# Score maxima by 32 queries of 4 heads, attention results turned by VectorE, single tiles at the start

### What does this kernel compute?

```python
def block(x, Wq, Wk, Wv, Wo, W, disha):
    h = layernorm(x)
    q, k, v = heads(h @ Wq.T, 16), heads(h @ Wk.T, 4), heads(h @ Wv.T, 4)
    k, v = repeat(k, 4), repeat(v, 4)
    p = softmax(einsum('bhqd,bhkd->bhqk', q, k) * 16 ** -0.5 + causal)
    x = x + layernorm(merge(einsum('bhqk,bhkd->bhqd', p, v)) @ Wo.T)
    f = einsum('bsd,od->bso', x, W)
    pooled = x.reshape(*x.shape[:-1], 4, 64).sum(axis=-2)
    return x + layernorm(f + pooled @ disha)
```

### Which lines change?

A maximum instruction now covers 32 queries of 4 heads on the 128 partitions in place of 128 queries of one head, so that it needs keys only up to the end of its 32 queries. Its width is 128 * qt + 32 * (j + 1) keys for block j, where it was 128 * (qt + 1); there are 128 of them as before, over 34,816 columns in place of 40,960. QS is laid out so that the weights of such a matmul are one column in 8 (one in 16 in the parts of two tiles), and the score matmul reads runs of 4 columns. The maxima reach QS from the split tile by four DMAs for each unit, in pieces of 8 numbers, without a turn. The attention result is turned from PSUM by VectorE in blocks of 32 by 32, normed in SBUF, and turned back by VectorE. The first two tiles are parts of their own, GpSimd computes every low part, VectorE applies LN2 and finishes the output of every unit, and all places and banks are new.

```diff
+PART_TILES = [(0, (0,)), (0, (1,)), (0, (2, 3)), (1, (0, 1)), (1, (2, 3))]
...
-    HEADS_OF = [4, 2, 1, 1]
-    MAX_TILES = [(u, TH * m + s) for u in range(UNITS) for s in range(0, TH, HEADS_OF[UNIT_AT[u][1]])
-                 for m in range(2)]
+    BLOCKS = {0: [(0, 1, 2, 3)], 1: [(0, 1), (2, 3)], 2: [(j,) for j in range(NB)], 3: [(j,) for j in range(NB)]}
+    MAX_ITEMS = [(u, r, i, js) for u in range(UNITS) for i in range(TG) for js in BLOCKS[UNIT_AT[u][1]] for r in range(2)]
...
+        def queries(tile):
+            j = PART_OF_TILE[tile]
+            at0 = TG * NB * (tile - NT * PART_TILES[j][0] - PART_TILES[j][1][0])
+            return QS[:, QS_AT[j]:QS_AT[j + 1]].rearrange("p (m c) -> p m c", m=P), at0
...
-                sp.wait_ge(mT_ready, u + 1)
-                sp.dma_start(QS[MAX_ROW:P:MAX_STEP, b, :, P * qt:P * (qt + 1)].bitcast(F32),
-                             mT_sb[:, u, :]).then_inc(m_stacked[u], 16)
+                sp.wait_ge(m_split, u + 1)
+                for n in range(2 * P // TILE):
+                    row = MAX_ROW + MAX_STEP * n
+                    sp.dma_start(of_unit[row:row + 1, :, at0:at0 + w].bitcast(F32),
+                                 msplit[:, u, w * n:w * (n + 1)]).then_inc(m_stacked[u], 16)
...
-                    last = nc.tensor.matmul(bank("max", n)[:, w * i:w * (i + 1)],
-                                            QS[row:row + TILE, b, s, P * qt:P * (qt + 1)],
-                                            KS[row:row + TILE, b, s % TG, 0:w], start=True, stop=True,
-                                            skip_group_check=True)
+                        w = P * qt + QB * (js[k] + 1)
+                        last = nc.tensor.matmul(bank("max", item)[:, at0[item]:at0[item] + w],
+                                                of_unit[TILE * r:TILE * (r + 1), :, col0 + NB * i + js[k]],
+                                                KS[TILE * r:TILE * (r + 1), b, i, 0:w], start=True, stop=True,
+                                                skip_group_check=True)
...
-                nc.tensor.matmul(bank("s", s)[:].rearrange("p (h q) -> p h q", h=HG),
-                                 KS[row:row + TILE, b, i, P * kt:P * (kt + 1)],
-                                 QS[row:row + TILE, b, i:TH:TG, P * qt:P * (qt + 1)],
+                nc.tensor.matmul(bank("s", s)[:].rearrange("p (m j) -> p m j", j=NB),
+                                 KS[TILE * r:TILE * (r + 1), b, i, P * kt:P * (kt + 1)],
+                                 of_unit[TILE * r:TILE * (r + 1), :, col0 + NB * i:col0 + NB * (i + 1)],
...
+            def turn_o(u):
+                dve.wait_ge(pv_done, FIRST[u + 1] // KVH)
+                if u >= 2:
+                    dve.wait_ge(o_normed, u - 1)
+                nc.vector.transpose(o_turned[:, u % 2].rearrange("p (b h) r -> p h b r", h=HG),
+                                    bank("pv", u)[:].rearrange("p (h q b) -> p h b q", h=HG, b=NB)
+                                    ).then_inc(o_turned_done, 1)
...
+            def turn_back(u):
+                dve.wait_ge(o_normed, u + 1)
+                if u >= KEEP:
+                    dve.wait_ge(y_in_psum, u - KEEP + 1)
+                nc.vector.transpose(oT[:, u % KEEP].rearrange("p c (b q) -> p b c q", b=NB),
+                                    o_sb[:, u % 2].rearrange("p (b c h) d -> p b c (h d)", b=NB, c=NC)
+                                    ).then_inc(oT_ready, 1)
```

More of the change, by code:

```diff
@@ L30 @@
[L30 to L36, removed]
@@ L45 @@
[L45 to L51, removed]
@@ L65 @@
[L65 to L72, removed]
+    "triangles": {0: -996},
+    "zero_q": {0: -999},
@@ new lines @@
+    "ln1_stats": {0: -998, 1: -997, 2: -994, 3: -989, 4: 1},
+    "ln1_apply": {0: -995, 1: -993, 2: -992, 3: -990},
+    "sum_wf": {0: -991},
+    "wo_rows": {0: -988},
+    "wf_rows": {0: -987},
+    "wf_columns": {0: 4302},
+    "turn_o": {0: 2901, 1: 4601, 2: 6001, 3: 7002, 4: 8701, 5: 8704, 6: 8710, 7: 8712},
+    "invert_z": {0: 3001, 1: 6002, 2: 6701, 3: 8101, 4: 8703, 5: 8706, 6: 8711, 7: 8715},
+    "norm_o": {0: 3201, 1: 6301, 2: 7001, 3: 8201, 4: 8705, 5: 8708, 6: 8713, 7: 8717},
+    "turn_back": {0: 3301, 1: 6702, 2: 7003, 3: 8401, 4: 8707, 5: 8709, 6: 8714, 7: 8719},
@@ L81 @@
[L81 to L87, removed]
+    "ones_v": {0: -999},
@@ L88 @@
+    "ln1_rstd": {0: -997, 1: -994, 2: -993, 3: -987, 4: -984},
+    "neg_mean": {0: -998, 1: -977, 2: 1, 3: 201, 4: 801},
+    "ln1_apply": {4: -986, 5: -985, 6: -980, 7: -979},
+    "low_k": {0: -991, 1: -989, 2: -982, 3: 303, 4: 306},
+    "low_q": {0: -992, 1: -988, 2: -983, 3: 305, 4: 701},
+    "ones_k": {0: -996, 1: 304},
+    "zero_q": {4: -995, 5: -990, 6: -978, 7: 301},
+    "split_m": {0: -981, 1: -976, 2: 302, 3: 902, 4: 1501, 5: 1902, 6: 1905, 7: 2301},
[3 rows of a table added]
 }
 SP_AT = {
-    "stack_high_k": dict(enumerate([0, 4, 5, 8], 0)),
@@ L91 @@
[L91 to L97, removed]
+    "stack_high_k": {0: 0, 1: 4, 2: 9, 3: 16, 4: 19},
+    "stack_low_k": {0: 2, 1: 5, 2: 11, 3: 17, 4: 20},
@@ L133, in sandwich_kernel @@
     NEG = -3.0e38
+    QB = 32
+    NB = P // QB
+    NTB = S // QB
     TILE = 64
@@ L141, in sandwich_kernel @@
     MAX_ROW, MAX_STEP = len(Q_PART), TILE // 2
-    TH = H // 2
     TG = KVH // 2
     RING = 24
-    ZERO_STEPS = 4
-    ZERO_HEADS = TH // ZERO_STEPS
     KEEP = 4
-    LOAD_AT = [(b, t) for b in range(B) for t in range(NT)]
-    PART_AT = [(b, half) for b in range(B) for half in range(HALVES)]
     UNIT_AT = UNIT_ORDER
-    ROWS_OF = [LOAD_AT.index(unit) for unit in UNIT_AT]
-    PART_OF = [rows // 2 for rows in ROWS_OF]
+    ROWS_OF = [NT * b + qt for b, qt in UNIT_AT]
+    PARTS = len(PART_TILES)
+    PART_W = [P * len(tiles) for _, tiles in PART_TILES]
+    PART_OF_TILE = {NT * b + t: j for j, (b, tiles) in enumerate(PART_TILES) for t in tiles}
+    PART_OF = [PART_OF_TILE[rows] for rows in ROWS_OF]
     GROUPS = [0, 2, 1, 3]
@@ L159, in sandwich_kernel, with has, nth @@
     FIRST = [TILES.index((u, GROUPS[0], UNIT_AT[u][1])) for u in range(UNITS)] + [len(TILES)]
-    HEADS_OF = [4, 2, 1, 1]
-    MAX_TILES = [(u, TH * m + s) for u in range(UNITS) for s in range(0, TH, HEADS_OF[UNIT_AT[u][1]])
-                 for m in range(2)]
-    MAX_DONE = [sum(HEADS_OF[UNIT_AT[u][1]] for u, _ in MAX_TILES[:n + 1]) for n in range(len(MAX_TILES))]
-    NEED = [[2 * b + half for half in range(qt // 2 + 1)] for b, qt in UNIT_AT]
-    NEW_PARTS = [[j for j in NEED[u] if not any(j in NEED[v] for v in range(u))] for u in range(UNITS)]
[L169 to L174, removed]
+    MASKED = [s for s, (u, g, kt) in enumerate(TILES) if kt == UNIT_AT[u][1]]
+    BLOCKS = {0: [(0, 1, 2, 3)], 1: [(0, 1), (2, 3)], 2: [(j,) for j in range(NB)], 3: [(j,) for j in range(NB)]}
+    MAX_ITEMS = [(u, r, i, js) for u in range(UNITS) for i in range(TG) for js in BLOCKS[UNIT_AT[u][1]] for r in range(2)]
+    MAX_STEPS = []
+    for n in range(0, len(MAX_ITEMS), 2):
+        MAX_STEPS += [(n, n + 1)] if len(MAX_ITEMS[n][3]) > 1 else [(n,), (n + 1,)]
+    MAX_DONE = [sum(len(js) for _, _, _, js in MAX_ITEMS[:n + 1]) for n in range(len(MAX_ITEMS))]
+    NEED = [sorted({PART_OF_TILE[NT * b + t] for t in range(qt + 1)}) for b, qt in UNIT_AT]
+    NEW_PARTS = [[j for j in NEED[u] if not any(j in NEED[v] for v in range(u))] for u in range(UNITS)]
+    PE_STEPS = ["max_tile", "pv", "transpose_x", "project_kv", "project_q", "turn_v", "wf_means",
+                "out_project", "turn_x2", "ffn"]
     def at(table, step, place):
         return [i for i, p in table.get(step, {}).items() if p == place]
+    def has(table, step, i):
+        return i in table.get(step, {})
+    def nth(table, step, i):
+        return sorted(table[step]).index(i) + 1
     def places(table, main):
@@ L293, in sandwich_kernel @@
         const_ready = sem("const_ready")
+        tri_ready = sem("tri_ready")
+        causal_ready = sem("causal_ready")
         k_ones_ready = [sem(f"k_ones_ready{b}") for b in range(B)]
         v_ones_ready = sem("v_ones_ready")
-        q_zeroed = [sem(f"q_zeroed{b}") for b in range(B)]
-        split_zeroed = sem("split_zeroed")
+        q_zeroed = [sem(f"q_zeroed{j}") for j in range(PARTS)]
         wfsum_ready = sem("wfsum_ready")
@@ L348, in sandwich_kernel, with ln1_at @@
         x2T_ready = sem("x2T_ready")
+        x2T_by_dve = sem("x2T_by_dve")
         f_in_psum = sem("f_in_psum")
         f_scaled = sem("f_scaled")
+        out_pooled = sem("out_pooled")
         out_ready = sem("out_ready")
-        last_oT_ready = sem("last_oT_ready")
-        last_x2T_ready = sem("last_x2T_ready")
-        last_out_ready = sem("last_out_ready")
         out_stored = sem("out_stored")
+        def ln1_at(j):
+            b, tiles = PART_TILES[j]
+            return NT * b + tiles[0], len(tiles)
@@ L357, in load_x @@
+        QS_AT = [sum(PART_W[:j]) * HG * TG for j in range(PARTS + 1)]
         def load_x(queue, i):
```

(178 more changed lines are left out.)

496 lines of the change are left out of this document (226 added, 270 removed), and 21 rows, old and new, of tables (ACT_AT, PE_AT, POOL_AT).

### What does the profiler show before the change?

One profiled execution on the slowest core, in us unless ns is written; L12 is line 12 of the kernel. 1 busy time (PEld: TensorE's weight loads), 2 busy tenths in 40 slices (PEclk: granted clock), 3 DMA queues, 4 the chain that ended last, 5 costly groups with the idle time before them and its releaser, 6 DMA issues.

```text
span 103.3 us, 2221 instructions; the slowest of 8 cores (103.0 to 103.3 us)
## 1 busy us (share of the span) xinstructions
PE 94.5 (91%) x595; PEld 55.7 (54%) x595; DVE 77.9 (75%) x328; ACT 77.1 (75%) x186; POOL 63.2 (61%) x133
## 2 busy tenths in 40 slices
PE   4989698997999999999999899999999999999910
PEld 1338477973745735663457433644453646688800
DVE  3367999999799999999998668987982220458571
ACT  3952435262958859999899899999998999688810
POOL 7765989992678379435883217510741849268870
PEclk9999999999999999999999999999999999999995
DMA  2978466343154800200000000000000110000232
GB/s 52 296 188 253 113 190 217 100 128 79 25 202 125 294 6 3 102 6 6 0 0 0 4 9 0 3 0 6 0 10 6 57 51 0 0 0 13 69 127 102
DMA packets 8219, 7.34 MB, mean 71 GB/s; under 512 B 784, under 2 KB 7952, under 8 KB 8208
## 3 DMA queue, kind: packets, MB, share of 16 engines
q1 hardware_dynamic: 7920, 6.95, 22.2%
q10 hardware_dynamic: 288, 0.26, 0.8%
HBM read 2.10 MB, written 1.05 MB: 30 GB/s over the span
## 4 chain that ended last, share of the span: by engine, by line
PE 61%; DMA 10%; ACT 8%; SPq 6%; issue 5%; POOL 3%; DVE 2%; POOLq 1%; ACTq 0%
PE ps_bank L632 16%; PE ps_bank L616 11%; PE ps_bank L598 9%; DMA dish_sb<-dish 6%; PE ps_bank L659 6%; PE ps_bank L677 4%; ACT PT L772 4%; ACT ln_squares L791 4%; PE ps_bank L641 4%; SPq L359 3%; DMA QS<-q_split 2%; DMA KS<-k_split 2%; PE ps_bank L649 2%; POOL ln_rstd L1033 2%; PE ps_bank L551 2%
## 5 line engine op out<-in xcount | busy, mean ns | idle before, releaser
L902 DVE CUSTOM_DVE_ANT_0 masked_scores<-ps_bank,causal 128x128 bf16<-128x128 f32 (+3 forms) x128 | 54.0, 486 | 4.3 <-PE ps_bank L598 4.2
L772 ACT ACTIVATE PT<-ps_bank 128x512 f32<-128x512 f32 x80 | 42.2, 606 | 2.2 <-PE ps_bank L616 1.7
L1102 POOL TENSOR_SCALAR_AFFINE_SELECT PT<-PT 128x512 f32<-128x512 f32 x32 | 19.6, 634 | 12.7 <-ACT PT L772 12.6
L598 PE MATMUL ps_bank<-KS,QS 64*128 64x128 f32 (+3 forms) x128 | 22.3, 353 | 1.0 <-DMA KS<-k_split 0.7
L616 PE MATMUL ps_bank<-QS,KS 64*128 64x512 f32 x80 | 20.8, 434 | 0.0
L632 PE MATMUL ps_bank<-PT,V 128*32 128x512 f32 x160 | 20.3, 601 | 0.1
L598 PEld LDWEIGHTS ps_bank<-KS,QS 64*128 64x128 f32 x128 | 13.3, 185 | 8.9 <-DVE m_raw L902 3.3
L616 PEld LDWEIGHTS ps_bank<-QS,KS 64*128 64x128 f32 x80 | 10.5, 184 | 6.0 <-DVE m_raw L902 1.9
L1033 POOL TENSOR_TENSOR ln_rstd<-ln_veps,powexp 128x1 f32<-128x1 f32 (+1 forms) x20 | 11.8, 590 | 1.7 <-POOL ln_veps L1039 0.2
L902 DVE DVE_READ_ACCUMULATOR2_ANT m_raw<- 128x1 f32 x128 | 10.6, 82 | 0.0
L911 DVE RECIPROCAL rz<-ps_bank 128x16 f32<-128x16 f32 x8 | 2.0, 255 | 9.5 <-PE ps_bank L641 9.5
(11 more groups left out here) (84 smaller groups left out, 129.1 us busy)
## 6 DMA issues: line engine op xcount, KB each, us to landing
QS<-q_split SPq DMA_DIRECT2D x9, 256.0 KB, 2.6
block_out<-xhat SPq DMA_DIRECT2D x8, 128.0 KB, 1.9
x_sb<-x SPq DMA_DIRECT2D x7, 128.0 KB, 5.0
KS<-k_split SPq DMA_DIRECT2D x12, 64.0 KB, 2.1
QS<-q_split SPq DMA_DIRECT2D x6, 128.0 KB, 2.2
wout_sb<-wout SPq DMA_DIRECT2D x1, 512.0 KB, 5.9
wqkv_sb<-wqkv SPq DMA_DIRECT2D x1, 256.0 KB, 3.3
x_sb<-x ACTq DMA_DIRECT2D x1, 128.0 KB, 2.9
```

Source lines behind the costliest of these rows:

```text
L598: last = nc.tensor.matmul(bank("max", n)[:, w * i:w * (i + 1)], QS[row:row + TILE, b, s, P * qt:P * (qt + 1)], KS[row:row + TILE, b, s % T ...
L772: nc.scalar.activation(PT[:, s % RING, :], bank("s", s)[:], ACT.Exp).then_inc(exp_done, 1)
L902: nc.vector.tensor_tensor_reduce(out=masked_scores[:, done % 3, 0:w], in0=bank("max", n)[:, w * i:w * (i + 1)], in1=causal[:, S - w:S], sc ...
L1102: nc.gpsimd.affine_select(out=v, in_=v, compare_op=ALU.is_ge, fill=0.0, base=0, pattern=[[0, HG], [1, P]], channel_multiplier=-1).then_inc ...
```

### How fast was the old version?

| what | before |
|---|---|
| device time, median of 3 runs | 105.78 us (105.72 to 105.93) |
| the profiled execution: span on the slowest core | 103.3 us |
| TensorE busy, all | 94.5 us (91%) |
| VectorE busy, all | 77.9 us (75%) |
| ScalarE busy, all | 77.1 us (75%) |
| GpSimd busy, all | 63.2 us (61%) |
| VectorE, 128 maxima (L902) | 54.0 us, 486 ns each |
| TensorE, 128 matmuls for them (L598) | 22.3 us |
| TensorE, turning the maxima (L607) | 2.3 us |
| ScalarE, 80 exponentials (L772) | 42.2 us |
| ScalarE, copies oT (L782) and mT_sb (L766) | 2.6 and 2.0 us |
| start of the first matmul for a maximum | 15.24 us |

### What was predicted before the run?

The prediction took VectorE and then TensorE to bound the kernel. From 105.8 us it took 6.5 us for TensorE and 1.0 us for the start, and added 1.8 us of costs: 100.1 us, range 95.5 to 106.5 us.

### Faster or slower?

The edit cost 30.7% of the run time.

The changed kernel took 138.18 us (median of 4 runs, 137.88 to 139.25); the kernel before took 105.85 us beside it (105.72 to 105.93). The ratio is 1.307, 95% interval 1.301 to 1.313: 32 us slower.

The account below looks back on a forecast made before the run.

Parts of the forecast that it names:

- the forecast gains: Savings expected over the kernel before: 6.5 us on TensorE's path and about 1 us at the start.
- Two engines bound the kernel in turn: VectorE 9.96 and TensorE 9.92 of 10 us busy from 30 to 40 us; TensorE always busy from 80 to 90 us.
- the weights, the split maxima and waits of the new order: Costs counted against the gains: maxima weights 32 or 64 bytes apart, maxima in 32-byte pieces, new waits; 1.8 us together.
- Spaced weights, the named way to slower at 106.2 us: Doubled 185 ns loads add 23.7 us on TensorE's load path, 7.9 us unhidden; slower by over 0.2% had chance 0.29.
- The split maxima in pieces of 32 bytes: Moving the maxima in small pieces, one of three costs counted together at 1.8 us.
- 6.5 us gained on TensorE: TensorE loses about 13 us of turning and maxima columns over eight units; about 6.5 us, in the second sequence, on the path.
- 1.0 us from an earlier start: Single tiles should start the first half, where VectorE is full, about 1 us earlier.
- hardly gains: VectorE saves 6.4 us on maxima but pays 8.8 us for turns, less small steps moved elsewhere; first half keeps its length.

### Why was the prediction wrong?

The forecast was 100.1 us; the kernel took 138.2 us. The main cause is GpSimd's causal mask, which the forecast had no term for. The query stack was rearranged so that a score tile's columns run over 4 blocks of queries innermost, and the mask's pattern therefore broke into runs of 4 in place of 128. Each select of a 128x512 tile went from 634 to 1,591 ns, 32 of them 30.6 us. Put alone into the kernel before, the new pattern took it from 105.1 to 133.2 us; taken alone out of the changed kernel, it brought that from 138.2 to 114.4 us.

The mask isn't the whole error. With its old pattern the changed kernel was still 8.8% slower than the kernel before, 14 us above the forecast: the forecast gains did not show either. With adjacent weights and one DMA for the maxima besides, it was 2.9% slower, and the cause of this rest stays open.

- **"Two engines bound the kernel in turn", TensorE and VectorE.** This was so before the change and no longer after it. GpSimd, busy for 61% of the span, had no place in the prediction. But its masks come four at a time, and the product with V waits for all four: four masks, 2.5 us at 0.63 us each, became 6.2 us, and TensorE stood at 4.32 of 10 us busy late in the kernel. GpSimd's idle time elsewhere didn't help. The gaps also lowered the granted clock: in the kernel before with only the new mask pattern, the same matmuls kept TensorE busy for 106.2 us in place of 94.5 us, at a mean clock of 0.896 in place of 0.989.
- **1.8 us for "the weights, the split maxima and waits of the new order".** This is the step that failed. It listed three small costs and left out the one changed instruction with the largest busy time of its engine, 19.6 us. Its price was 28.2 us put in alone and 23.8 us taken out alone. The instruction's shape, 128x512, is the same as before; what is new is its access pattern, which follows from the new order of the queries.
- **Spaced weights, the named way to slower at 106.2 us.** The load did grow, from 185 to about 0.30 us, which is 1.6 times and not twice. With the old mask pattern, adjacent weights gave back about 1.2 us of time (ratio 1.088 to 1.077, within the noise), and 2.0 to 2.9 us where three of the four DMAs for the maxima were left out too (110.91 to 108.96 us), against the 7.9 us that were feared. The Trainium skill, Advanced Engine Details and Errata, section "SBUF Cachelines", says that each access to a different 16-byte line pays a penalty; the trace agrees, as weights 32 or 64 bytes apart load in 0.29 us and adjacent ones in 0.18 us, and the score matmuls, which now stream runs of 4 columns (16 bytes), took 441 ns on a core at full clock where they took 434 ns.
- **The split maxima in pieces of 32 bytes.** There are four DMAs for each unit in place of one, issued one after another. With the first of them only, which leaves out all but the high parts of 8 heads' maxima, and with the old mask pattern, the time fell by 3.3 us (ratio 1.088 to 1.057). The cost was in the issuing as much as in the landing: at one change of unit it took 4.6 us from the first issue to the first score tile, 1.9 us of it the last landing.
- **6.5 us gained on TensorE.** The turning of results and maxima did leave TensorE (5.0, 3.0 and 2.3 us busy). Yet on a core at full clock, with the old mask, TensorE was busy 97.1 us where it was busy 94.5 us before: the matmuls for the maxima took 27.9 us in place of 22.3 us in spite of 15% fewer columns, and the projections of q, k and v, in five parts in place of four, 14.7 us in place of 12.0 us. With adjacent weights the former took 22.8 us, so even then the fewer columns saved nothing.
- **1.0 us from an earlier start.** The first matmul for a maximum came at 20.1 us in place of 15.24 us. In front of it stood copies of the mask triangle on VectorE (2.4 us, one of them 1.87 us where the others took 0.17 us), the normed input only after them, ScalarE's two spaced writes of q (0.65 us each for a tile), the low part on GpSimd, and the DMAs for k and q in a row.
- **VectorE "hardly gains".** The prices were right: 681 ns for a maximum at 512 columns, turns of 0.71 and 0.42 us. The balance was not: with the old mask pattern VectorE was busy for 81.7 us on a core at full clock, where it was 77.9 us before, since the turns (9.0 us) outweighed what the maxima gave back (54.0 to 48.5 us), and the triangle copies (2.4 us) and more of the second layer norm came to it. It was also missed that a norming with both inputs in SBUF can be held by GpSimd, once for 7.65 us; with the old mask pattern the eight normings of a core took 3.8 us in all. The slowdown doesn't rest on this: the kernel before with only the new mask pattern lost its 28.2 us with normings of 424 ns.

### What carries over to other kernels?

A new layout changes every instruction that reads it, also those whose shape stays the same: list them all, and price the access pattern of each, above all the number of its innermost runs. An engine that is 61% busy is not one with room; look at what waits for it and how its work is bunched, and count the time that gaps cost at the lower clock. And when VectorE work moves from PSUM to SBUF inputs, look at what GpSimd does beside it.

### What did the runs show of the hardware?

- GpSimd's affine select of 128x512 fp32 costs 634 ns with 4 runs, 726 ns with 16 and 1,582 ns with 128: about 7.6 ns for each innermost run of the pattern, with the same contiguous data.
- A weight load of 64x128 took 0.18 us from adjacent fp32 columns and 0.29 us from columns 32 or 64 bytes apart (medians).
- ScalarE wrote 128x512 of q with 64 bytes from one number to the next in 1,052 ns, where adjacent writes took 593 ns.
- A VectorE product of two SBUF inputs, 421 ns by its median, lasted 7.65 us beside uninterrupted work of GpSimd, through the ends of several of its instructions; a later one, inside a row of seven masks, lasted 1.17 us.
- With gaps of TensorE while it waited for masks of 1.58 us, its mean granted clock was 0.896 where it was 0.989, and the same 595 matmuls kept it busy for 106.2 us in place of 94.5 us.
